# A three-stage decoder layer on one core: half of the probabilities' transfers issued by ACT's queue, and four smaller reorderings

## The diff under test

- `move_probs` is split: in each tile SyncE issues the DMAs of quads 0 and 1, ACT those of quads 2 and 3. ACT's stand behind `take_yT` and ahead of the slots' exponents.
- `load_x1T` waits from tile 4 on for `av_done` of t-3 instead of `q_done` of t-1; tile 0's x1T is loaded one chunk earlier.
- The mixer's DVE does `residual` of chunk c ahead of `turn_rows` of chunk c-2.
- d_bv's load is issued in the step of tile LAST-3 instead of behind the tiles; in tiles LAST-2 and LAST-1 the output projection stands ahead of the slots' transposes.
- In combine, the layer norm's factors (negated mean, logarithm, exponential, product) are worked out by ACT instead of DVE.

```diff
     def load_x1T(sp, t, u):
-        wait_later(sp, s["q_done"], t - 1)
+        if known(t, *range(4)):
+            wait_later(sp, s["q_done"], t - 1)
+        else:
+            sp.wait_ge(s["av_done"], t - 3)
...
-    def move_probs(sp, t):
+    def move_probs(eng, t, halves):
-        sp.wait_ge(s["pT_done"], t + 1)
-        wait_later(sp, s["av_done"], t)
+        eng.wait_ge(s["pT_done"], t + 1)
+        wait_later(eng, s["av_done"], t)
         for j in range(SBLOCKS):
             n = min(QUAD, CTX - j * QUAD)
-            for i in range(QUADS):
-                sp.dma_start(prT[j * QUAD:j * QUAD + n, i, :, :], pT[i * QUAD:i * QUAD + n, j, :, :]).then_inc(s["prT_in"], 16)
+            for i in halves:
+                eng.dma_start(prT[j * QUAD:j * QUAD + n, i, :, :], pT[i * QUAD:i * QUAD + n, j, :, :]).then_inc(s["prT_in"], 16)
@@ SyncE
+                if c == END - 2:
+                    sp.wait_ge(first["x1T_stored"], 16 * QUADS * BATCH)
+                    load_x1T(sp, 0, 0)
                 if c == END - 1:
...
-                    load_x1T(sp, 0, 0)
...
-                    move_probs(sp, t + 1)
+                    move_probs(sp, t + 1, (0, 1))
...
+                if known(t, LAST - 3):
+                    slots["fetch_value_bias"](sp)
@@ TensorE
+                if known(t, LAST - 2, LAST - 1):
+                    project_out(pe, t)
                 if before(t, 2):
                     turn_slots(pe, t - 2)
-                project_out(pe, t)
+                if not known(t, LAST - 2, LAST - 1):
+                    project_out(pe, t)
@@ ACT
             exponents(act, 1)
+            move_probs(act, 0, (2, 3))
...
                     first["normalise"](act, LATE_ROWS[t])
+                if ahead(t, 1):
+                    move_probs(act, t + 1, (2, 3))
                 if before(t, 2):
                     slot_exponents(act, t - 2, u)
@@ DVE, mixer
+                first["residual"](dve, c)
                 if c >= 2:
                     first["turn_rows"](dve, c - 2)
-                first["residual"](dve, c)
@@ GpSimd
             tiles(pool, step)
+            pool.wait_ge(s["sc_done"], TILES)
             slots["spread_bias"](pool)
@@ d_bv's load
+    def fetch_value_bias(sp):
+        sp.dma_start(dbv[:], io["d_bv"]).then_inc(s["dbv_in"], 16)
+
     def fetch_rows(sp):
-        sp.dma_start(dbv[:], io["d_bv"]).then_inc(s["dbv_in"], 16)
@@ combine
     def factors(dve, i, u):
-        norm_factors(nc, dve, s["ln_step"], LN_STEPS * i, T2, stats[u])
-        nc.vector.scalar_tensor_tensor(stats[u][:, :, 11:12], stats[u][:, :, 6:7], -1.0, stats[u][:, :, 9:10], ALU.mult, ALU.mult).then_inc(s["stats_done"], 1)
+        dve.wait_ge(s["ln_step"], i + 1)
+        nc.vector.memset(stats[u][:, :, 8:9], EPS)
+        for j in range(T2):
+            last = nc.vector.bn_aggr(stats[u][:, j, 6:8], stats[u][:, j, 0:6])
+        last.then_inc(s["agg_done"], 1)
...
     def normalise(act, i, u, half):
-        act.wait_ge(s["stats_done"], i + 1)
+        act.wait_ge(s["agg_done"], i + 1)
+        nc.scalar.activation(minus_mean, mean, ACT.Copy, scale=-1.0)
+        nc.scalar.activation(log_var, var, ACT.Ln, bias=eps[:, 0, :]).then_inc(s["ln_act"], 1)
+        act.wait_ge(s["ln_act"], LN_ACT * i + 1)
+        nc.scalar.activation(rstd, log_var, ACT.Exp, scale=-0.5).then_inc(s["ln_act"], 1)
+        act.wait_ge(s["ln_act"], LN_ACT * i + 2)
+        for j in range(T2):
+            last = nc.scalar.activation(shift_by[:, j, :], minus_mean[:, j, :], ACT.Copy, scale=rstd[:, j, :])
+        last.then_inc(s["ln_act"], 1)
+        act.wait_ge(s["ln_act"], LN_ACT * i + 3)
...
     def activate(act):
+        nc.scalar.preload_act_table_set("natural_log_exp_and_others")
         exponents(act, 0, 0)
```

More of the change, by code:

```diff
@@ L1360, in _ @@
             load_x1T(sp, 3, 1)
-            move_probs(sp, 0)
+            move_probs(sp, 0, (0, 1))
             first["store"](sp, END - 2)
@@ L1370, in step @@
                     store_x2(sp, t - 1, 1 - u)
+                if before(t, 1):
                     store_x2T(sp, t - 1)
                 if ahead(t, 1):
-                    move_probs(sp, t + 1)
+                    move_probs(sp, t + 1, (0, 1))
                 if before(t, 1):
@@ L2198, in take_values @@
                                            ALU.mult, ALU.add).then_inc(s["vo_out"], 1)
-    return dict(fetch_half_unit=fetch_half_unit, wait_ring=wait_ring, fetch_extra=fetch_extra, fetch_rows=fetch_rows, fetch_biases=fetch_biases, stream=stream, spread_bias=spread_bias, constants=constants,
+    return dict(fetch_half_unit=fetch_half_unit, fetch_value_bias=fetch_value_bias, wait_ring=wait_ring, fetch_extra=fetch_extra, fetch_rows=fetch_rows, fetch_biases=fetch_biases, stream=stream, spread_bias=spread_bias, constants=constants,
                 clear=clear, turn_token=turn_token, output_bias=output_bias, multiply=multiply, value_outputs=value_outputs,
@@ L2231, in combine_parts @@
     xr = [room.sb([P, T2, D]) for i in range(2)]
-    stats = [room.sb([P, T2, 12]) for i in range(2)]
+    stats = [room.sb([P, T2, 13]) for i in range(2)]
     out = [room.sb([P, T2, D]) for i in range(2)]
@@ L2236, in combine_parts @@
     s = st.sems("sc_done", "sc_out", "top_done", "shifted", "exp_done", "den_done", "rden_done", "normed", "pr_turned", "prT_done",
-                "o_done", "res_done", "ln_step", "stats_done", "out_done", "last_done", "last_tokens")
+                "o_done", "res_done", "ln_step", "agg_done", "ln_act", "out_done", "last_done", "last_tokens")
     stored = st.pair("stored")
@@ L2240, in combine_parts @@
     LAST = STEPS - 1
+    LN_ACT = 3
     out_v = io["out"].rearrange("(t p) n -> p t n", p=P)
@@ L2332, in factors @@
     def factors(dve, i, u):
-        norm_factors(nc, dve, s["ln_step"], LN_STEPS * i, T2, stats[u])
-        nc.vector.scalar_tensor_tensor(stats[u][:, :, 11:12], stats[u][:, :, 6:7], -1.0, stats[u][:, :, 9:10], ALU.mult, ALU.mult).then_inc(s["stats_done"], 1)
+        dve.wait_ge(s["ln_step"], i + 1)
[3 more added lines that the diff above has]
+        last.then_inc(s["agg_done"], 1)
     def scale_last(dve, u):
-        dve.wait_ge(s["stats_done"], STEPS)
+        dve.wait_ge(s["ln_act"], LN_ACT * STEPS - 1)
         dve.wait_ge(stored[u], 16 * (STEPS // 2 - 1))
@@ L2351, in normalise @@
     def normalise(act, i, u, half):
-        act.wait_ge(s["stats_done"], i + 1)
+        mean, var, eps, rstd, log_var, shift_by, minus_mean = (stats[u][:, :, n:n + 1] for n in range(6, 13))
+        act.wait_ge(s["agg_done"], i + 1)
[8 more added lines that the diff above has]
+        act.wait_ge(s["ln_act"], LN_ACT * i + 3)
         wait_later(act, stored[u], 16 * half)
@@ L2611 @@
     io["x1T"] = nc.dram_tensor("scratch_x1T", [TOKENS, D], F32).ap()
+    io["probs"] = nc.dram_tensor("scratch_probs", [TOKENS, SBLOCKS * HEADS * QUAD], F32).ap()
     io["x2"] = nc.dram_tensor("scratch_x2", [TOKENS, D], F32).ap()
```

## The program it belongs to

```python
# 1. mixer: state-space layer, 16 heads, chunked
proj = x @ W_in.T; xBC, dt = split(proj); conv over 4 taps; Y = ssd(x, A, B, C); out = (Y / norm) @ W_out.T
# 2. cross attention on a context of 77 rows, 16 heads of 32, causal mask
att = softmax(mask(q @ k.T / sqrt(32))); y = att @ v; out = y @ o_w + o_b
# 3. experts on slots: 16 learned slots attend over the 2048 tokens (dispatch),
#    each slot goes through its own gated MLP (512 -> 2048 -> 512, 16 experts),
#    and the tokens attend over the 16 slots (combine)
def _layernorm(x, g, b):
    mu = jnp.mean(x, axis=-1, keepdims=True)
    var = jnp.mean(jnp.square(x - mu), axis=-1, keepdims=True)
    return (x - mu) * jax.lax.rsqrt(var + EPS) * g + b
```

## Where the time went without the edit

| what | value |
|---|---|
| time, median of 3 runs | 1599.2 us (1592.55 to 1602.01) |
| the profiled execution: its own time / span in the profile | 1607.49 / 1605.4 us |
| PE busy | 1358.8 us (85%) |
| DVE busy | 806.1 us (50%) |
| ACT busy | 407.3 us (25%) |
| POOL busy | 218.3 us (14%) |
| granted TensorE clock, mean | 0.904 |
| 440 to 570 us: PE busy, granted clock | 106.46 of 130 us, 0.86 |
| 570 to 692 us | 105.91 of 122 us, 0.89 |
| 692 to 790 us | 79.16 of 98 us, 0.86 |
| 790 to 976 us | 163.36 of 186 us, 0.91 |
| 1470 to 1606 us (combine and a little before) | 126.15 of 136 us, 0.98 |
| 570 to 692 us: ACT busy | 40.23 of 122 us |

### One profiled run, no edit

One profiled execution on the slowest core, in us unless ns is written; L12 is line 12 of the kernel. 1 busy time (PEld: TensorE's weight loads), 2 busy tenths in 40 slices (PEclk: granted clock), 3 DMA queues, 4 the chain that ended last, 5 costly groups with the idle time before them and its releaser, 6 DMA issues.

```text
span 1605.4 us, 26682 instructions
## 1 busy us (share of the span) xinstructions
PE 1358.8 (85%) x10085; PEld 814.0 (51%) x10085; DVE 806.1 (50%) x1866; ACT 407.3 (25%) x998; POOL 218.3 (14%) x182
## 2 busy tenths in 40 slices
PE   7999999999787779988889977887667677679997
PEld 4777767767655556666566755422111111115553
DVE  0757667777667657665666763300000000003998
ACT  2333443433133223333333332100000000001333
POOL 1111111001031111211212121000000000001221
PEclk9999999999997889888998988988887878879999
DMA  9433324423444674456554437899999999995573
GB/s 350 139 122 106 98 77 116 112 79 100 112 113 124 184 224 117 124 165 203 157 138 126 116 95 236 322 405 417 425 426 427 426 424 429 427 422 213 183 234 121
DMA packets 131141, 354.56 MB, mean 221 GB/s; under 512 B 19227, under 2 KB 56731, under 8 KB 113000
## 3 DMA queue, kind: packets, MB, share of 16 engines
q1 hardware_dynamic: 128744, 338.62, 60.3%
q10 hardware_dynamic: 2304, 14.68, 2.7%
HBM read 290.85 MB, written 42.21 MB: 207 GB/s over the span
## 4 chain that ended last, share of the span: by engine, by line
PE 31%; DMA 25%; DVE 17%; SPq 13%; issue 6%; ACT 3%; POOL 0%; DVEq 0%; ACTq 0%; POOLq 0%
DMA all_ring<-in_e_Wg 20%; SPq L1035 10%; PE mix_scores L1782 4%; PE mxw_bank L184 4%; DMA all_space<-all_more 4%; PE mxw_bank L1047 3%; SPq L697 3%; DVE all_ring L254 3%; PE mxw_bank L1083 3%; PE mxw_bank L1111 3%; PE mxw_bank L2263 2%; PE mix_scores L1805 2%; DVE all_ring L612 1%; ACT all_ring L203 1%; DVE all_more L874 1%
## 5 line engine op out<-in xcount | busy, mean ns | idle before, releaser
L1782 PE MATMUL mix_scores<-all_ring,all_space 128*32 128x512 f32 x968 | 148.7, 709 | 77.4 <-DMA all_ring<-in_e_Wg 41.3
L1832 DVE TENSOR_TENSOR all_space<-all_space 128x512 f32<-128x512 f32 x16 | 11.1, 694 | 378.5 <-ACT all_space L1841 378.5
L184 PE MATMUL mxw_bank<-all_ring,all_space 128*128 128x256 f32 x768 | 178.6, 386 | 1.6 <-DMA all_space<-in_WinT 1.6
L184 PEld LDWEIGHTS mxw_bank<-all_ring,all_space 128*128 128x128 f32 x768 | 144.4, 191 | 33.0 <-issue 10.8
L1302 POOL TENSOR_TENSOR all_space<-all_space,all_more 128x1232 f32<-128x1232 f32 x32 | 72.6, 2269 | 423.9 <-DVE all_more L1217 423.9
L1805 PE MATMUL mix_scores<-all_ring,all_space 128*32 128x512 f32 x480 | 114.2, 748 | 10.2 <-DVE all_space L1835 10.2
L1841 ACT ACTIVATE all_space<-mix_scores 128x512 f32<-128x512 f32 x32 | 19.1, 597 | 407.9 <-PE mix_scores L1791 407.9
L1782 PEld LDWEIGHTS mix_scores<-all_ring,all_space 128*32 128x32 f32 x968 | 31.0, 119 | 177.4 <-DMA all_ring<-in_e_Wg 69.7
L1083 PE MATMUL mxw_bank<-all_space 128*128 128x512 f32 x248 | 118.8, 624 | 1.4 <-ACT all_space L1195 1.4
L254 DVE SCALAR_TENSOR_TENSOR all_ring<-all_ring,all_space 128x256 f32<-128x256 f32 x192 | 84.4, 481 | 54.0 <-ACT all_ring L203 51.7
L809 PE MATMUL mix_scores<-all_space,all_ring 128*128 128x512 f32 x240 | 105.4, 592 | 0.0
(11 more groups left out here) (319 smaller groups left out, 2102.2 us busy)
## 6 DMA issues: line engine op xcount, KB each, us to landing
all_ring<-in_e_W SPq DMA_DIRECT2D x55, 2048.0 KB, 24.8
all_ring<-in_e_Wg SPq DMA_DIRECT2D x28, 2048.0 KB, 26.2
all_space<-all_more SPq DMA_DIRECT2D x256, 64.0 KB
all_ring<-in_xT SPq DMA_DIRECT2D x8, 1024.0 KB, 9.1
all_ring<-scratch_rates SPq DMA_DIRECT2D x64, 128.0 KB, 4.5
all_z<-in_x SPq DMA_DIRECT2D x16, 512.0 KB, 5.3
scratch_x1T<-all_more SPq DMA_DIRECT2D x128, 64.0 KB, 1.8
all_space<-scratch_x SPq DMA_DIRECT2D x32, 256.0 KB, 3.1
```

Source lines behind the costliest of these rows:

```text
L184: last = nc.tensor.matmul(bank[:, i * BT:(i + 1) * BT], hold["win"][:, k, m * P:(m + 1) * P], hold["xT"][b % 2][:, k, :], start=(k == 0), ...
L1782: last = nc.tensor.matmul(bank[w][q * ROWS:(q + 1) * ROWS, :], hm[u][:, k, :], weights[k % 2][:, q * FQ:(q + 1) * FQ], start=(k == 0), sto ...
```

## Expected

TensorE was the engine to shorten in the 32 attention tiles, stopped by a loop on SyncE's queue. Terms 4 + 1 + 1 + 45 = 51 us, taken as 47, since stops rarely go in full: likeliest 1552 us, range 1532 to 1583.

## On the chip

The kernel now needs 4.3% less time.

| | median | range | ratio to before (95% interval) |
|---|---|---|---|
| before | 1600.4 us | 1592.6 to 1602.0 | 1 |
| changed | 1529.4 us | 1527.2 to 1532.0 | 0.9566 (0.9531 to 0.9602) |
| changed, second chip | 1527.8 us (before there 1605.2) | 1523.7 to 1530.7 | 0.9517 (0.9487 to 0.9546) |

The change takes 71 us on the first chip and 77 us on the second; the forecast was 47.

The account below looks back on a forecast made before the run.

Parts of the forecast that it names:

- the mixer's swap: In the mixer, VectorE's residual ahead of turn_rows: forecast to give 0 us.
- the earlier x1T load: Before the attention tiles: first x1T load ends 5.26 us of the chain; issuing it a chunk earlier gives 4 us.
- the attention stage: The 32 attention tiles, 440 to 990 us: shorter stops and quicker matmuls, less waits appearing elsewhere, give 45 us.
- The stops for the landing: Attention tiles: TensorE's 20 stops for the turned probabilities mostly vanish, 45 of 62 us.
- Quicker matmuls: Attention tiles: matmuls slower behind a stop, about 0.5 us for each of 20 stops, 10 us won.
- Waits elsewhere: Attention tiles: 10 us lost to waits that appear elsewhere, ACT's longer turn above all.
- The issues: SyncE's queue in the attention tiles: 6 of 12 issues taken off, 4.6 us per tile.
- Combine: TensorE is busy 93% of combine, so shorter VectorE work gives only its last step, 1 us.
- The expert stream only moves: The expert stream is bound by its bytes and only moves forward with its start.
- d_bv's load and the order of the last tiles: Near 992 us: d_bv's load has 2.63 us in the chain, perhaps 1 won; x2T's last load is awaited there too.
- The strongest way to the other side: ACT's queue holds each of 32 tiles 1 us longer: 32 us lost against 10 won, 1621 us; slower by over 0.5%: 0.06.

Follow-up runs that it names:

- all small reorderings undone: Changed kernel with tile 0's x1T a chunk later, x1T loads waiting for queries, d_bv's load behind the tiles, output projection behind slots' transposes everywhere: 1542.8 us, ratio 0.9606.

## Review

### Why the forecast fell short: the step that failed and the steps that held

The measured gain is 71 us (77 on a second chip) and the forecast was 47, with 1532 us as the fast end of the range; the kernel took 1529.4. The main cause of the gain was named rightly: with only the 12 moves of each tile split between SyncE and ACT, and nothing else changed, the kernel before took 1554 us instead of 1605, a ratio of 0.9695 or 49 us. Taking this split out of the changed kernel cost 52 to 60 us, by which of its two measured ratios (0.9566 and 0.9517, on two chips) is taken.

**The step that failed: the work ahead of the attention tiles.** The forecast gave the mixer's swap 0 us and the earlier x1T load 4 us. The two alone, put into the kernel before, gave 22 us (ratio 0.9863, 17 to 27 us): 8 us for the swap alone and 10 us for the load alone. That is 18 us of the miss of 24. The profiles put it lower: TensorE's first multiplication with the values came 14.8 us sooner, with the two alone as in the changed kernel, which is 11 us of the miss. The rest of the miss is in the attention stage, and in 4 us that were taken off the forecast's sum of 51 because stops rarely go in full.

- The swap was called worthless without a row for it. TensorE's waits before hold one of 15.6 us in 13 stops, for VectorE's residual, in the mixer, where TensorE is the busiest engine. VectorE did a turn of 1.24 us, which nobody hurried for, ahead of the residual that TensorE's next scores need. With the order reversed 1.4 us are left. With the swap alone, little more than half of the 14 us reach the end: TensorE arrives sooner at tile 0's queries and waits longer for x1T (11.3 us instead of 6.4).
- The x1T load was priced by the piece of the chain that is its transfer, 5.26 us. TensorE's wait for it was 6.4 us, and it grows with what makes the mixer shorter. In the changed kernel, issuing this load a chunk later made it 12.7 us and the first multiplication with the values 8.7 us later; the time rose by 5 to 13 us, by which of the two ratios is taken. A forecast from pieces of the old chain prices a load at what it blocks today, not at what it blocks once the rest is faster.

**The attention stage: 45 us forecast, 49 us measured with the split alone (43 to 55), and 52 to 60 by taking it out.** Here the mechanism held; the total was a little low and its parts were off both ways. The parts are read from single profiled executions, whose spans differ by 59 us with the split alone, 10 more than the medians.

- The stops for the landing fell from 62.0 to 12.9 us with the split alone: 49, where 45 were forecast.
- Quicker matmuls were sized at 10 us. TensorE's busy time fell by 31 us. The forecast had scaled the excess of the one group behind the stop, 1.65 against 1.08 us. The next group, the slots' scores, was slow too: its 480 matmuls in the attention stage took 361 ns in the mean before and 310 in the changed kernel, 17.5 us in all. Filler matmuls in front of the wait, in the kernel before, show that a part of this is time and not only busy time: with 62.9 us of added work, and every transfer as it was, TensorE's other work took 48.7 us less and the kernel 15 us less (24.6 in the profiled pair). The rest turned into waiting for the moves. So 10 us may have been near what quicker matmuls give by themselves; with the split this was not measured apart.
- Waits elsewhere were put at 10 us. The one for ACT's exponents behind its new issues rose by 25 us (8.7 to 33.8).
- The issues were priced at 4.6 us per tile. SyncE finishes its last move 7.1 us after its first store in the mean of 30 tiles, instead of 10.8: 3.6 us. The gain did not need the full 4.6: a stop was 3.1 us in the mean, and the slow matmuls behind it went with it. Tiles with no prefetch beside them went from 15.8 to 14.1 us apart; with the fillers in the kernel before they were 15.0 apart.

**Combine: 1 us forecast, 3.6 us in the profile.** That TensorE bounds its steps held: from the first to the last scores 114.9 us became 114.1. The end behind them shortened by 2.8 us (24.2 to 21.4). 1.4 us of it lie between the last statistics and the last scaling (1.5 us instead of 2.9 with the factors on VectorE); another 1.1 us lie in VectorE's last statistics, which ended 1.8 us after TensorE's last matmul behind the small steps for the rows before, and now end 0.7 us after it. By ratio the factors' move is 1.3 us with an interval too wide to tell it from none.

**The expert stream only moves** held: 442.4 us from the first expert matmul to the first scores of combine before, 442.2 after.

**d_bv's load and the order of the last tiles: 1 us forecast.** With the x1T load a chunk later the kernel took 1541.8 us, and with all small reorderings undone 1542.8; the rest of them is within the measurement. No run had d_bv's load or the order of the last tiles alone. The other wait of the x1T loads had no effect that can be seen (1524.0 us with the old wait, 1527.8 with the new one, on two chips, with overlapping intervals of the ratio).

**The strongest way to the other side** was ACT's queue holding back the slots' exponents. It is real, and it is TensorE's largest wait in the changed kernel's attention stage, 20.3 us: with only the output projection, which does not need the exponents, moved ahead of that wait in all tiles, the kernel took 1519 us (ratio 0.9466 against 0.9517 on the same chip). It did not cost 32 us because TensorE has other work until then: it waited for the exponents in 21 stops, about 1 us each, where ACT's six issues take 4.2 us in the median of the tiles; in one of the slowest tiles, near 741 us, 1.8 us of its 5.6 were seen.

The Trainium skill, "DMA: Bandwidth & Descriptors", section "Issuing engines are not separate DMA queues", says that issuing from several engines saves only the sequencer's time and that this is usually small beside the DMA itself. The trace agrees with the first half: the same 12 moves, on the same 16 DMA engines, gave 3.6 us of issue time per tile. It was not small here, since 12 issues (8 of 64 KB and 4 of 26 KB) took 8.3 to 9.8 us in a loop of 15.

The 58.6 us of the attention stage are spread over all tiles. Ten of them, which hold the mixer's last rows and the weights that ACT loads meanwhile (tiles 3 to 7 and 14 to 18), took 194.4 us before and 171.0 now, 2.3 us less each; the other 21 distances from tile to tile are 1.7 us shorter each. What stays open is what holds the ten: three of them were over before the first 2 MB prefetch was issued, and no run moved these loads.

### What to carry to other kernels

Before a part of a change is called worthless, look up the wait that it could end: one list of the tensor engine's waits over the whole run would have shown the 15.6 us. A stop of the bounding engine can cost its length and the slower work behind it, in every group until the clock is back; how much of that is time, and how much only turns into the next wait, needs a run (48.7 us less work gave 15 to 25 us here). When DMAs are moved to a second queue, look at what that engine does next, and give the bounding engine something else to do ahead of it.

### What was not expected of the hardware

- **Two queues that issued at once slowed each other in some tiles, and hardly in most.** In the median of 30 tiles SyncE's four stores took 2.04 us beside ACT's issues and 1.87 us without them, and ACT's six moves 4.19 us, 0.70 each, as quick as SyncE's on its own (8.29 us for 12, 0.69 each). In the slowest tiles the stores took 3.76 and 3.87 us and ACT's six 5.58 and 5.29. The Trainium skill, "Perfetto Trace Analysis", section "DMA Instruction — HWDGE (DVE, Sync)", says that the descriptor generator is locked for exclusive use during an issue and that the wait for the lock is part of the reported duration. The slowest tiles would fit that, while in most tiles both queues issue at once without such a wait to be seen; no run here shows the lock itself.
- **Stops of about 3 us left the matmuls of two groups behind them slower, single ones by up to twice.** The granted clock of the attention stage was 0.88 with the stops, 0.95 with half the moves on ACT, and 0.97 when fillers kept TensorE working through them; single executions of the slots' scores lay at 272 ns at the quick end and 583 at the slow, as the two levels of 2.4 and 1.2 GHz would have it. The Trainium skill, "TensorE: Matmul & The Clock Gate", section "What's actually happening", says that a block gates the clock by how busy the engine has lately been. The three granted clocks agree.
